# A cross-attention and MoE kernel on eight cores: a new order of its step list, shorter warm-up pieces, and one more wait on GpSimd

**Trace summary.** The page is one execution under the profiler, slowest core; times in us unless marked ns, Lnnn a source line. Parts: engine busy times, 40 slices in busy tenths (PEclk is TensorE's granted clock), DMA queues, the critical chain, the costliest instruction groups (busy, mean ns, idle before and its releaser), DMA issues.

```text
span 195.0 us, 3425 instructions; the slowest of 8 cores (194.3 to 195.0 us)
## 1 busy us (share of the span) xinstructions
PE 188.6 (97%) x1324; PEld 159.7 (82%) x1324; DVE 112.4 (58%) x233; ACT 112.6 (58%) x196; POOL 45.0 (23%) x54
## 2 busy tenths in 40 slices
PE   7999999999979999998999999999999999999995
PEld 7999979999868878767899789889999984785662
DVE  0050698897884487487556696795895940000063
ACT  0064344669758274658515979739847956746600
POOL 1000112141611170312610020000000790900900
PEclk9999999999999999999999999999999999999999
DMA  5999999999910000010050000000000000000001
GB/s 146 257 296 313 339 331 326 348 327 318 289 52 0 0 3 0 0 59 0 0 218 0 0 5 0 0 0 3 0 0 3 0 0 0 0 2 3 0 0 54
DMA packets 5489, 18.01 MB, mean 92 GB/s; under 512 B 609, under 2 KB 1121, under 8 KB 5090
## 3 DMA queue, kind: packets, MB, share of 16 engines
q1 hardware_dynamic: 5474, 17.80, 28.4%
HBM read 17.54 MB, written 0.26 MB: 91 GB/s over the span
## 4 chain that ended last, share of the span: by engine, by line
PE 87%; ACT 5%; DVE 4%; issue 3%; POOL 1%; DVEq 0%; ACTq 0%; POOLq 0%
PE psum L291 13%; PE psum L1021 13%; PE psum L293 13%; PE psum L292 13%; PE psum L922 5%; PE psum L1153 4%; PE psum L1079 4%; PE psum L1251 4%; PE psum L901 3%; PE psum L989 2%; PE psum L1195 2%; PE psum L913 2%; PE psum L1095 2%; PE psum L1010 1%; DVE l_s L816 1%
## 5 line engine op out<-in xcount | busy, mean ns | idle before, releaser
L1021 PE MATMUL psum<-w12r 128*128 128x256 f32 x128 | 30.0, 381 | 0.2 <-DVE c_lo L634 0.2
L1021 PEld LDWEIGHTS psum<-w12r 128*128 128x128 f32 x128 | 23.5, 190 | 3.7 <-issue 0.8
L855 DVE RECIPROCAL rec<-psum 128x512 f32<-128x512 f32 x1 | 3.4, 3357 | 28.5 <-PE psum L1227 28.5
L291 PE MATMUL psum<-e_lo,xn_hi 128*128 128x256 f32 x64 | 18.3, 287 | 0.0
L292 PE MATMUL psum<-e_hi,xn_lo 128*128 128x256 f32 x64 | 18.1, 283 | 0.0
L293 PE MATMUL psum<-e_hi,xn_hi 128*128 128x256 f32 x64 | 18.1, 283 | 0.0
L456 POOL TENSOR_TENSOR part_sum<-part_sum,l_s 128x1024 f32<-128x1024 f32 x6 | 14.3, 2386 | 15.2 <-ACT l_s L600 14.6
L419 POOL TENSOR_SCALAR small<-small 128x2 f32<-128x2 f32 x12 | 3.4, 284 | 53.5 <-DVE small L654 53.5
L569 ACT ACTIVATE w12r<-w12r,w_neg 128x255 f32<-128x255 f32 x32 | 13.8, 496 | 2.9 <-DMA w12r<-in_fw 2.9
L644 DVE BATCH_NORM_STATS2 small<-xs 128x6 f32<-128x256 f32 x32 | 11.9, 413 | 6.4 <-DMA xs<-in_x 6.1
L291 PE MATMUL psum<-xTD_lo,se_hi 128*128 128x256 f32 (+1 forms) x44 | 15.5, 352 | 0.0
(11 more groups left out here) (180 smaller groups left out, 465.7 us busy)
## 6 DMA issues: line engine op xcount, KB each, us to landing
w12r<-in_fw SPq DMA_DIRECT2D x16, 512.0 KB, 16.2
xTA<-in_xT SPq DMA_DIRECT2D x4, 256.0 KB, 15.6
xs<-in_x SPq DMA_DIRECT2D x4, 256.0 KB, 15.7
slot_s<-in_slot SPq DMA_DIRECT2D x1, 1024.0 KB, 21.5
se_f<-in_slotT SPq DMA_DIRECT2D x1, 1024.0 KB, 22.1
w_f<-in_w SPq DMA_DIRECT2D x1, 1024.0 KB, 6.2
wo0s<-in_wo SPq DMA_DIRECT2D x1, 640.0 KB, 15.5
wk0s<-in_wk SPq DMA_DIRECT2D x1, 512.0 KB, 4.6
```

The lines of the kernel that those rows point to most:

```text
L291: nc.tensor.matmul(outp, lhs[0], rhs[1], start=start, stop=False, skip_group_check=True)
L1021: last = mm(bank[5][:, m * D:(m + 1) * D], w12r[g % WBUFS][:, w1c + m * P:w1c + (m + 1) * P], w12r[g % WBUFS][:, w2c:w2c + D], start=c == ...
```

**Old kernel.**

| | before |
|---|---|
| median of 3 runs | 197.46 us (196.85 to 197.67) |
| profiled execution, its own time | 198.09 us |
| its span from first to last instruction, slowest core | 195.0 us |
| TensorE busy | 188.6 us (97%) |
| VectorE busy | 112.4 us (58%) |
| ScalarE busy | 112.6 us (58%) |
| GpSimd busy | 45.0 us (23%) |
| share of TensorE in the chain that ended last | 87% |
| mean DMA share, first 50 us | about 1.0 |

**Reference program.**

```python
x = x + xattn0(layernorm(x), ctx, Wq, Wk, Wv, Wo, bo)   # windowed softmax attention, 64 keys
x = x + ffn0(layernorm(x), W1, b1, W2, b2)              # linear: two GEMMs in a row, weights per 256-token group
x = x + xattn1(layernorm(x), ctx, Wq, Wk, Wv, Wo)       # sigmoid attention, 16 heads
# last block, soft mixture of experts
logits   = rms_norm(x) @ rms_norm(slot_embeds).T         # 1024 x 1024
slots    = softmax(logits, over experts).T @ rms_norm(x)
out      = softmax(logits, over all slots) @ (gelu(slots @ w1) @ w2)
x = x + out
```

**Modification.** Three things change. ORDER is another order of the same steps, but for the warm-ups: on every engine steps stand in other places. `WARM_UP` goes from 4 to 2 matmuls for each `warm` step, and there are nine `warm` steps in place of eight, so 18 matmuls (36 records) in place of 32 (64 records). In `rstd` on GpSimd, for the norms A, B and C, the addition of the variance floor of group g also waits until the power of group g-1, the instruction that reads the same tile, is done.

```diff
-WARM_UP = 4
+WARM_UP = 2
...
-ORDER = """fold.0.0 rstd.A.0 keys_out warm.0 warm.6 ld_k0 fold.0.1 warm.4 warm.2 rstd.A.1 ld_ctx warm.3 warm.5 keys ld_w.0.0 center
-stats.A.0 aggr.A.0 scores_max.0 values_out scores_out.0 heads_k_out warm.1 fold.0.2 fuse.0.0 ld_q0 softmax_sum.0 warm.7
-ld_w.0.1 softmax_rec.0 heads_k stats.A.1 fold.0.3 softmax_out.0 bias.0 heads_v_out aggr.A.1 rstd.B.0 ld_v0 fuse.0.1 softmax.0
...
+ORDER = """ld_k0 ld_ctx warm.0 warm.1 fold.0.0 warm.2 fold.0.1 warm.3 ld_w.0.0 warm.4 warm.5 warm.6 warm.7 keys ld_q0 keys_out center
+fuse.0.0 ld_w.0.1 stats.A.0 ld_x.0 warm.8 ld_w.0.2 ld_xT.0 ld_w.0.3 fuse.0.1 ld_v0 ld_x.1 heads_k aggr.A.0 fuse.0.2 rstd.A.0
+rstd.A.1 scores_max.0 scores_out.0 rstd.B.0 scores.0 values_out values rstd.A.2 ld_b2 ld_pack fuse.0.3 stats.A.1 ld_o0 ld_xT.1
...
                 if ch != "D":
                     pool.wait_ge(st_ready[ch], 2 * g + 2)
+                    if g >= 1:
+                        pool.wait_ge(rs_ready[ch], g)
                     g_.tensor_scalar(sc["ve" + ch], sc["mv" + ch][:, 1:4:2], LN_EPS, None, ALU.add).then_inc(ve_ready[ch], 1)
```

More of the change, by code:

```diff
@@ L45 @@
 LN_EPS, NORM_EPS = 1e-5, 1e-12
-WARM_UP = 4
+WARM_UP = 2
 WPARTS = 4
 WBUFS = 3
-ORDER = """fold.0.0 rstd.A.0 keys_out warm.0 warm.6 ld_k0 fold.0.1 warm.4 warm.2 rstd.A.1 ld_ctx warm.3 warm.5 keys ld_w.0.0 center
-stats.A.0 aggr.A.0 scores_max.0 values_out scores_out.0 heads_k_out warm.1 fold.0.2 fuse.0.0 ld_q0 softmax_sum.0 warm.7
-ld_w.0.1 softmax_rec.0 heads_k stats.A.1 fold.0.3 softmax_out.0 bias.0 heads_v_out aggr.A.1 rstd.B.0 ld_v0 fuse.0.1 softmax.0
-ld_xT.0 rstd.A.2 csplit.0 scores_max.1 values scores.0 fuse.0.2 scores_out.1 fuse.0.3 attend_out.0 stats.B.0 probsT_out.0
@@ L57 @@
[L57 to L83, removed]
@@ L84 @@
-hidden_out.6.0 shift.7 hidden.7.0 hidden.7.1 process.2.1 process.2.0 part.5 process.3.0 hidden_out.6.1 ld_w.3.3 process.3.1
-processedT.0 sums_out hidden_out.7.0 hidden_out.7.1 res processedT.1 mix.0.0 ld_w.3.1 e2.6 part.6 sums procT_out.0 mix.1.0
-ld_slot e2.7 procT_out.1 mix.0.1 mix.1.1 part.7 proc_out.0 fill.0 ld_slotT res_out proc_out.1 finish
+ORDER = """ld_k0 ld_ctx warm.0 warm.1 fold.0.0 warm.2 fold.0.1 warm.3 ld_w.0.0 warm.4 warm.5 warm.6 warm.7 keys ld_q0 keys_out center
+fuse.0.0 ld_w.0.1 stats.A.0 ld_x.0 warm.8 ld_w.0.2 ld_xT.0 ld_w.0.3 fuse.0.1 ld_v0 ld_x.1 heads_k aggr.A.0 fuse.0.2 rstd.A.0
@@ new lines @@
+rstd.A.1 scores_max.0 scores_out.0 rstd.B.0 scores.0 values_out values rstd.A.2 ld_b2 ld_pack fuse.0.3 stats.A.1 ld_o0 ld_xT.1
+fold.0.2 heads_v probsT.0 scores.1 softmax_sum.0 aggr.A.1 softmax_rec.0 attend.0 ld_w.1.0 ld_kv1 l1_keys ld_w.1.1 bias.0
+heads_k_out fuse.1.0 fold.0.3 softmax.0 ld_w.1.3 softmax_out.0 heads_v_out ld_xT.2 probsT_out.0 scores_max.1 csplit.0
+attend_out.0 ld_w.1.2 scores_out.1 fuse.1.1 stats.B.0 rstd.A.3 fold.1.0 fold.1.1 aggr.B.0 l1_keys_out scores.2 xT.B.0
+softmax_sum.1 rstd.B.1 l1_values softmax.1 softmax_rec.1 normed.B.0 scores_max.2 stats.A.2 softmax_out.1 fold.1.3 rstd.C.0
@@ new lines @@
+fold.1.2 aggr.A.2 scores_out.2 fold.2.2 l1_values_out xT_out.B.0 fuse.1.2 stats.A.3 bias.1 probsT_out.1 ld_x.2 softmax.2
+probsT.1 wqo_lo rstd.B.2 aggr.A.3 se_scale fold.2.0 rstd.C.1 scores_max.3 softmax_sum.2 fuse.1.3 softmax_rec.2 softmax_out.2
+csplit.1 ffn_out.0 scores_out.3 attend_out.1 scores.3 stats.C.0 aggr.C.0 probsT_out.2 fold.2.1 stats.B.1 softmax.3 aggr.B.1
+ffn.0 ld_w.2.2 attend.1 probsT.2 attend_out.2 normed.B.1 normed.C.0 fuse.2.0 ld_xT.3 wqo attend.2 fuse.2.1 fold.2.3 fuse.2.2
+softmax_sum.3 softmax_rec.3 xT.B.1 softmax_out.3 xT_out.B.1 stats.B.2 twin xT_out.C.0 ld_x.3 fold.3.0 rstd.B.3 squares.1
@@ new lines @@
+probsT_out.3 xT.C.0 aggr.B.2 fuse.2.3 probsT.3 ffn.1 bias.2 normed.B.2 csplit.2 squares.0 ffn_out.1 stats.C.1 query_out.0
+attend_out.3 xT_out.B.2 query.0 attend.3 stats.B.3 xT.B.2 fold.3.2 aggr.C.1 fold.3.3 fold.3.1 fuse.3.0 sig.0.0 ffn.2 fuse.3.1
+aggr.B.3 se_out.0 xT.C.1 sig.0.1 sig_out.0.1 rstd.C.2 sig_out.0.0 normed.C.1 ffn_out.2 xT_out.C.1 fuse.3.2 query.1 fuse.3.3
+normed.B.3 sig_out.0.2 stats.C.2 aggr.C.2 se_out.2 val.0.1 se_out.1 val.0.0 rstd.D.0 sig_out.0.3 query_out.1 sig.1.0 bias.3
@@ new lines @@
+xT.C.2 normed.C.2 csplit.3 val_out.0.1 proj_out.0 stats.D.0 xT_out.C.2 rstd.C.3 xT_out.B.3 sig_out.1.1 xT.B.3 proj.0 ffn_out.3
+aggr.D.0 ffn.3 ld_w.2.0 sig.1.1 query.2 sig_out.1.0 sig_out.1.3 stats.C.3 aggr.C.3 sig_out.1.2 query_out.2 normed.C.3
+val_out.1.1 rstd.D.1 sig_out.2.0 ld_w.2.1 proj_out.1 val.1.1 val.1.0 sig.2.0 xT.C.3 proj.1 sig.2.1 sig_out.2.1 stats.D.1
+xT_out.C.3 normed.D.0 se_out.3 sig_out.2.2 aggr.D.1 sig_out.2.3 query.3 val.2.0 query_out.3 val.2.1 val_out.2.1 normed_out.D.0
+xT.D.0 xT_out.D.0 normed.D.1 sig.3.0 sig_out.3.1 proj_out.2 sig_out.3.0 ld_qo stats.D.2 normed_out.D.1 proj.2 sig.3.1
@@ new lines @@
+L_part.0.0 xT.D.1 val.3.0 val.3.1 rstd.D.2 ld_w.3.0 sig_out.3.2 sig_out.3.3 aggr.D.2 normed.D.2 ld_w.2.3 L_part.1.0 proj.3
+val_out.3.1 normed_out.D.2 L_part.2.0 xT.D.2 L_part.2.1 L_part.0.1 xT_out.D.1 proj_out.3 stats.D.3 aggr.D.3 L_part.1.1
+xT_out.D.2 xT.D.3 normed.D.3 xT_out.D.3 L_out.0 L_part.1.2 L_out.1 L_part.0.2 L_part.0.3 scale.0 scale.1 L_part.1.3 rstd.D.3
+L_part.2.2 L_out.2 T_out.0 T_out.1 normed_out.D.3 scale.2 L_out.3 L_out.4 L_part.2.3 scale.3 L_out.5 L.3 top.1 T.0 T.1 L.4
+scale.4 L.5 T.2 top.2 T_out.2 S.0 T.3 T.4 scale.5 top.3 L.6 T_out.3 T_out.4 part.1 T.5 S_out.0 top.4 T_out.5 ld_slot L.7 S.1
@@ new lines @@
+T.6 L_out.6 T.7 L_out.7 scale.6 part.2 S.2 top.5 topT hidden.0.0 scale.7 top.6 w1.0 top.7 T_out.6 w1.1 w1.2 hidden.1.0 S_out.1
+T_out.7 w1.3 S_out.2 spread ld_w.3.2 S.3 part.3 topT_out hidden_out.0.0 hidden.2.0 part.4 shift.0 hidden_out.1.0 e2.0
+hidden.3.0 fill.1 shift.1 hidden.0.1 e2.1 hidden.1.1 shift.2 part.5 e2.2 shift.3 shift.5 e2.3 shift.4 own S_out.3 hidden.2.1
+shift.6 hidden_out.2.0 hidden.3.1 hidden.4.0 hidden_out.3.0 hidden_out.0.1 process.0.0 process.1.0 process.0.1 process.1.1
+shift.7 hidden_out.1.1 hidden_out.2.1 hidden_out.3.1 e2.4 e2.5 hidden.4.1 hidden.5.0 hidden.5.1 hidden_out.4.0 ld_w.3.3
@@ L87 @@
+hidden_out.4.1 hidden.6.0 hidden.6.1 hidden_out.5.0 hidden_out.5.1 hidden_out.6.0 sums_out hidden.7.0 hidden.7.1 process.2.1
+hidden_out.6.1 process.2.0 hidden_out.7.0 process.3.0 process.3.1 hidden_out.7.1 processedT.0 res e2.6 processedT.1
+procT_out.0 e2.7 mix.0.0 procT_out.1 proc_out.0 sums part.6 mix.1.0 mix.0.1 mix.1.1 ld_w.3.1 fill.0 res_out part.7 proc_out.1
+finish ld_slotT
 """
```

**After the run.** The kernel needs nearly the same time, 0.43% more.

The change made the kernel slower by a little: 197.87 us in the median of 17 runs (197.40 to 199.23) against 197.02 us for the kernel before, measured beside it (17 runs). The ratio is 1.0043 with a 95% interval of 1.0029 to 1.0058, so the loss of 0.43% is small but clear of zero. The profiled execution of after took 197.71 us with a span of 195.9 us; before it was 198.09 and 195.0 us.

What follows compares the result with a forecast made beforehand. TensorE was taken as the bound, busy for 188.6 of 195.0 us. Gains of 1.0 (start), 1.2 and 0.6 us (waits) sum to 2.8 us, less 0.6 us for new waits: 195.3 us, range 193.7 to 197.3.

Steps and rivals of the forecast that it cites:

- lead at the start: Start of the kernel: with the shorter warm-up, useful work stands about 1.0 us ahead, not 3.1 us.
- 1.2 us from waits: Later in the kernel: waits of 1.2 and 0.6 us go, and 0.6 us is given back for new ones.
- the first weight product would start near 11.75 us: `fuse.0.0` waits for first weights (9.42 us), table load (1.28 us) and fold (0.91 us); starts only some 0.4 us earlier.
- a possible way to a slower kernel: The 2 us gap before `fuse.0.0` lowers TensorE's clock again, giving 198.5 us or so; chance of slower 0.12.
- Its price in the prediction, 3.2 us: Cost of another half-rate stretch behind the gap before `fuse.0.0`, taken equal to that of the first stretch.
- 29 of the first 48 records: Warm-up: about 29 records ran at half rate, until about 7.4 us; the new 32 should end near 7.8 us.
- The 1.2 us wait before the first query projection: Wait of `query.0`: gets a whole feed-forward step of group 1 as cover and should go, 1.2 us.
- the 0.6 us wait before the last value product: Wait of `val.3.0`: gets a logits part as cover and should go, 0.6 us.
- The 0.6 us set aside for new waits: Given back from the 2.8 us gain for new waits in an order with over a hundred moved steps.
- The extra GpSimd wait: The added GpSimd wait is on a long finished instruction and costs nothing.

**Why the prediction was wrong.**

**Main cause.** The shorter warm-up leaves TensorE idle for 1.7 to 2.3 us before the first weight product (`fuse.0.0`), where the kernel before had at most 0.9 us in its profiled execution, and behind this gap the granted clock of half of the cores falls from 1.00 to 0.50 (2.4 to 1.2 GHz) for about 3.4 us. In 17 runs of the changed kernel every run had a core with such a fall, 72 of 136 core spans in all, and the time is that of the slowest of eight cores. With four more warm-up steps in the gap and nothing else changed, only 1 of 80 core spans showed a fall and the kernel took 0.9982 of the time before (interval 0.9959 to 1.0004) in place of 1.0043 (1.0029 to 1.0058). With the short warm-up put into the old order alone it took 1.0058 (1.0028 to 1.0089). Both directions point to the same part.

**Two steps failed, and the fall of the clock is the smaller one in size.** The prediction had the kernel 2.2 us faster, and it came out 0.85 us slower, 3.0 us off. Filling the gap turned 0.85 us slower into 0.3 us faster, so the fall accounts for about 1.2 us. The other 1.9 us are in the gain itself: 1.0 us of lead at the start and 1.2 us from waits were summed, and with the clock held on 79 of 80 core spans 0.3 us of them was there. Without the fall the kernel would have been about level with before, and not faster as forecast.

**The gap was foreseen, the clock was not put into the sum.** The prediction said that the first weight product would start near 11.75 us behind a gap of 2 us. It started at 11.71 us on the slowest core, held by the same chain of load (landed by 9.46 us), table load (1.28 us) and fold (0.91 us). But the sum took the full clock for granted and kept the fall as a possible way to a slower kernel, with 0.12 as the chance of slower. That is the first step that failed. On core 4, which fell, the product took 3.28 us, and from its start to the start of the head products passed 5.8 us (11.71 to 17.49); on core 5, which did not, 4.1 us (10.88 to 14.98). So one fall costs 1.7 us there, more than the lead of 1.0 us that the shorter warm-up was to buy. Its price in the prediction, 3.2 us, was the whole loss of the first stretch of the kernel and about double what the second one cost. That price, set on top of a gain that wasn't there, gave 198.5 us; that the measured 197.87 us lies near it is chance.

**One core in two is enough.** The prediction argued with one core's rows. The cores that kept the clock had a median span of 193.5 us against 194.7 us for the kernel before, 1.2 us less; the fallen ones 195.5 us. The loads land at different moments on the cores (the context arrived at 7.33 us on core 4 and at 6.34 us on core 5), so the gap differs by core and run, and with eight of them one nearly always falls. A risk of a half per core is close to a certainty for the time. The median of the slowest core's span went from 195.2 to 196.1 us.

**The warm-up's own length was off.** 29 of the first 48 records were taken to run at the lower rate, so that 32 should last until 7.8 us. They took 5.95 us on core 4 and ended at 6.9 us, and on the eight cores they took 5.5 to 6.3 us. The lower rate therefore ended sooner than worked out from the one core of the kernel before whose 48 records took longest (8.54 us, against 7.3 us on another), and the warm-up was over before the context had landed, which added 0.75 us of idle time before the key projection on that core.

**Lead at the start: smaller than predicted.** About 1.0 us was predicted. With the old order and the short warm-up, the cores with full clock took 193.9 us against 194.65 us for the kernel before, 0.75 us less; in a later group of runs 193.4 against 194.7 us. But these are only the cores that did not fall, and in the later trace of that kernel they are cores with early loads: there the first weights landed at 7.7 to 8.4 us on the three that kept the clock and at 8.2 to 9.9 us on the five that fell. With the gap filled, where nearly all cores count, the median span was 194.1 against 194.7 us, 0.6 us less, and that of the slowest core 195.05 against 195.2 us.

**Two waits gone, two new ones: the second step that failed.** The 1.2 us wait before the first query projection and the 0.6 us wait before the last value product went, as predicted. The 0.6 us set aside for new waits was too little, against 2.0 us that came: 1.6 us before the transpose of the second attention's first group, and 0.4 us before one of the last block. With the gap filled, the slowest core of the profiled execution also waited 0.9 us for the weights of the values, whose load had moved back; the prediction did not price the new order of the loads. The balance of 1.8 us gone and 2.0 us new is nothing, and the new order with the old warm-up had a median span of 194.6 us against 194.65 us. The 1.6 us wait and, by the trace, the old 1.2 us wait have one source. GpSimd's subtraction of a 128x1024 tile, 2.3 us long, holds VectorE; in the kernel before it held the norm ahead of the third group's feed-forward (2.77 us for the pair), behind which the subtraction for the query projection stood, in the changed kernel the norm that the transpose needs (2.76 us in place of 0.73). The new order only moved the collision. In the kernel with the gap filled and the subtraction made to wait for that norm, the norm took 0.73 us, the 1.6 us wait went, another VectorE operation grew from 0.42 to 2.13 us, and the median span was 0.5 us shorter. That the old 1.2 us wait goes in the same way was not tried.

**The extra GpSimd wait costs nothing that shows**, as predicted. The addition of the variance floor waits for the power of the group before, and the waits of GpSimd name no idle time for it. The loss appears without it, in the old order with the short warm-up, and the new order with the old warm-up has it and no loss. It was not run alone.

**What to carry to other kernels.**

Warm-up matmuls have two uses: they fill the time until the data are there, and they keep the clock until the dependent work can run. Here eight of them could go from the stretch ahead of the key projection once the gap behind it held eight in place of four; with none in the gap the clock fell. So look for the idle stretches on the core where the loads land latest, and at the granted clock of every core, as the busy share shows nothing of it. Before pricing such a stretch from one core's rows, read how much they vary over the cores. When a wait is removed by reordering, look for what made the producer late: here a GpSimd operation that held VectorE moved with the order and made a wait elsewhere.

**What the runs showed of the hardware.**

- The granted clock fell behind idle stretches of TensorE of 2 to 3 us in all: in the profiled execution the five cores with 2.3 to 2.8 us of idle time before the key projection and the first product fell, and the three with 1.7 to 2.1 us did not. The division isn't sharp: with the short warm-up in the old order one core kept its clock behind 2.3 us. A fall lasted about 3.4 us: the windows of 1 us of core 4 lack 0.37, 0.50, 0.50 and 0.34 of the full clock, 1.71 us together, which at half rate is 3.4 us. It cost 1.7 us.
- At the very start the granted clock is given as 1.00 while warm-up records take 0.21 us each (19 in 4.02 us) against 0.11 us later; this stretch can be seen only in the durations.
- A 2.3 us GpSimd tensor_tensor that reads SBUF held a VectorE tensor_scalar (2.76 us for a pair of 0.73) and, moved by 0.7 us, a VectorE tensor_tensor with both inputs in SBUF (2.13 us for one of 0.42). The page "SBUF — State Buffer" of the Trainium skill (section "Who interferes with whom") describes one port pair that VectorE's 2-port modes and GpSimd take for a whole instruction, with the other side blocked, and says that a VectorE operation with two SBUF inputs contends with a GpSimd operation that reads SBUF. Both measurements agree with it; that the norm ran in a 2-port mode is not shown by itself.
